# First loads of an eight-core decoder kernel: the first tokens and part of the early weights ahead of everything else

## The edit

`early` is loaded in two parts. The first (identity, vectors, Wq, Wk, head mask: 413 columns, 206.5 KB) and chain a's tokens (128 KB) are issued at once. The tokens of b, c and d, the contexts and the late loads, and on ScalarE's queue the rest of `early`, `fused` and `gru`, are issued when chain a's tokens have landed. Scaling the query bias has a signal of its own, the lambdas wait for the second part, ScalarE's warm-up stands ahead of the second issue, and there are five idle products for eight. The four lists are other ones: in ScalarE's the second `w` stands as entry 28 and not as entry 20. Of the lists, the first lines of three are shown.

```diff
@@ -94,9 +94,10 @@
 }
 
 
-IDLE_PRODUCTS = 8
-EARLY = {"c_ident": 128, "vectors": NV, "L0_attn_Wq": 128, "L0_attn_Wk": 128, "L0_attn_Wv": 128, "L0_attn_bv": 128,
-         "c_hmask": 4, "lambdas": 4 * HD0}
+IDLE_PRODUCTS = 5
+EARLY = {"c_ident": 128, "vectors": NV, "L0_attn_Wq": 128, "L0_attn_Wk": 128, "c_hmask": 4,
+         "lambdas": 4 * HD0, "L0_attn_Wv": 128, "L0_attn_bv": 128}
+N_FIRST = 128 + NV + 2 * 128 + 4
 FUSED = {"L0_xattn_Wk": 128, "L0_xattn_Wq": 128, "L0_xattn_Wv": 128, "L0_attn_Wo": 128, "L0_xattn_gru_wih": 384}
 GRU = {"L0_xattn_gru_whh": 384, "L0_attn_bo": 128}
 LATE = {"L0_ffn_gate_w": NE, "L0_ffn_expert_bias": NE, "c_iota8": NE, "c_peT": 128, "c_kmask": 2 * NCLS,
...
     "pe": (
-        "aaabbabaabwabbccaacabddababcaccbadbacaddbcdcbcbaabcabdcddcbbdaacdbdcdcabbdaaadccdacbbbaaddbdcacabaac"
+        "aaaabbcbcaabcwabbaacabddaccbadacababdbadcbdbcbcababcdacddcdbdabcabdccdadabdbadacccabddbdbbaaccbaadda"
...
     "act": (
-        "waabbaaacbababacdbawabacadccwbcbcbbadbddcwdcdbccaadcdadbwdbadacaabdbbccbbaacaddbcacbdcaccddbddcaacad"
+        "awabcbaaacbabadbacaadabcbacwbwbcbbdbcdadwcdcddbcacacddadwdbbacaaabdbbccdbdbacaaccbdacccabddbcadadcad"
...
     "dve": (
-        "aaawwwabbbwbacwacbdcadbacwbdbwdcaaabaccwdbcbwaadaaabddacwcabbcbababcabdawddbbabbdabcccaccwbcwbdddcdc"
+        "aaawabwbwcbwcwcbacawbaaddcwdbbbdcaaacwabcddbbwaaaabacwddawcbcbbbabaacabdaddwbbadbacbcccbcawcdbddwddb"
...
@@ -195,7 +196,7 @@
         early = sb("early", [128, sum(EARLY.values())])
         n_late = sum(LATE.values()) - LATE["c_vmask"]
         gru, late = sb("gru", [128, sum(GRU.values())]), sb("late", [128, n_late])
-        ident, vcol, wq0, wk0, wv0, bv0, hmask, lam_in = columns(early, EARLY)
+        ident, vcol, wq0, wk0, hmask, lam_in, wv0, bv0 = columns(early, EARLY)
         whh, cb1 = columns(gru, GRU)
         lam_in = lam_in.rearrange("p (i d) -> p i d", i=4)
         mgate, ebias, iota8, peT, kmask, ywq, ywk, ywv, ywo, ybo, fgate, fgb = columns(late, {n: w for n, w in LATE.items() if n != "c_vmask"})
@@ -361,6 +362,7 @@
         SPLIT = ((wup_h[:, 0:1024], wup_l[:, 0:1024], wup[0], 1.0), (wup_h[:, 1024:2048], wup_l[:, 1024:2048], wup[1], 1.0),
                  (wq1_h[:], wq1_l[:], wq1, 1.0), (wk1_h[:], wk1_l[:], wkv1[:, 0:128], D ** -0.5))
 
+        values_loaded, query_bias_set = sem("values_loaded"), sem("query_bias_set")
         early_loaded, fused_loaded, late_loaded = sem("early_loaded"), sem("fused_loaded"), sem("late_loaded")
 
         set_vec = sem("set_vec")
@@ -394,7 +396,9 @@
                 sp.dma_start(ch.cin[:], a["ctx_tok"][:, k * GB:k * GB + GB, :]).then_inc(ch.ctx_loaded, 16)
                 sp.dma_start(ch.cT[:], a["ctx_feat"][:, k * GB:k * GB + GB, :]).then_inc(ch.ctx_loaded, 16)
 
-            for k in range(NCH):
+            load_tokens(0)
+            sp.wait_ge(chains[0].x_loaded, 16)
+            for k in range(1, NCH):
                 load_tokens(k)
             for k in range(NCH):
                 load_context(k)
@@ -886,11 +890,13 @@
         def _(act):
             f = nc.scalar.activation
 
-            act.dma_start(early[:], a["early"]).then_inc(early_loaded, 16)
+            act.dma_start(early[:, 0:N_FIRST], a["early"][:, 0:N_FIRST]).then_inc(early_loaded, 16)
+            act.wait_ge(set_vec, 1)
+            f(warm[:], mhalf[:, 0:1], ACT.Exp)
+            act.wait_ge(chains[0].x_loaded, 16)
+            act.dma_start(early[:, N_FIRST:], a["early"][:, N_FIRST:]).then_inc(values_loaded, 16)
             act.dma_start(fused[:, 0:sum(FUSED.values())], a["fused"]).then_inc(fused_loaded, 16)
             act.dma_start(gru[:], a["gru"]).then_inc(fused_loaded, 16)
-            act.wait_ge(set_vec, 1)
-            f(warm[:], mhalf[:, 0:1], ACT.Exp)
 
             def programs(ch):
                 A, S, B, C = ch.A, ch.S, ch.B, ch.C
@@ -904,7 +910,7 @@
                 def a_q():
                     yield from a_xnT_out(0, ch.a_xnT[:].rearrange("p b t -> p (b t)"))
                     yield
-                    act.wait_ge(set_vec, 2)
+                    act.wait_ge(query_bias_set, 1)
                     act.wait_ge(*A["qk_ps"].at(1))
                     f(ch.qT[:].rearrange("p b t -> p (b t)"), ch.PA[:, 1, 0:GT], ACT.Identity,
                       scale=HD0 ** -0.5, bias=bqs[:]).then_inc(A["qT_r"].sem, 1)
@@ -1711,7 +1717,9 @@
 
                 yield
                 dve.wait_ge(early_loaded, 16)
-                v.tensor_scalar(bqs[:], vcol[:, V_BQ:V_BQ + 1], HD0 ** -0.5, None, ALU.mult)
+                v.tensor_scalar(bqs[:], vcol[:, V_BQ:V_BQ + 1], HD0 ** -0.5, None, ALU.mult).then_inc(query_bias_set, 1)
+                yield
+                dve.wait_ge(values_loaded, 16)
                 v.tensor_tensor(lam_pr[:], lam_in[:, 0::2, :], lam_in[:, 1::2, :], ALU.mult).then_inc(set_vec, 1)
                 v.tensor_scalar(rzb[:, 2:3], vcol[:, V_BHH + 2:V_BHH + 3], 0.5, None, ALU.mult)
                 yield
```

More of the change, by code:

```diff
@@ L114 @@
+        "cacccabdbcdadcbcdbacdabcaadabdcbdbadcbcdaccdbadddacbaadcbabcdbbacbdccadcbdaddabcaabadcbbdcabbcdccaac"
+        "bdaaadabbdcdbbbaccbbacdbacbacbaddbcdddacdbddbcabbbaccbabbcddacadcdbdaacbcdbbdcbdaacbbadcababacbadbaa"
+        "dbababbabccaacbacddaabcdcbcddcbcabddacddacabccdbcdadacdccbddadaadcabcdbcdbcadacdacbdabcdbccbadcaadad"
+        "bdccbcbcbddadadcabaccdcdbdbdaabacdccddcdbbabaaaddccdcababbdcbcdddccddbbcc"
     ),
     "act": (
-        "waabbaaacbababacdbawabacadccwbcbcbbadbddcwdcdbccaadcdadbwdbadacaabdbbccbbaacaddbcacbdcaccddbddcaacad"
@@ L117 @@
-        "abadbcdbcbabcacdacdbddbcdabcaacdabadbbdbcbcaccacbdabdcdbcadadacaabdbdbbccdcabccaaaadaaadcaddbacdbccb"
-        "bcbacccbabdbbcbcdddcbbdcdddbddddabbbbcaabababdaaabbaaccdcdbcbdacadccabdddccbdadbaccadcdabadaccbabbda"
-        "cadcabccdbdddbcbadccdadcdbabadcabdcbcdbcdcd"
+        "awabcbaaacbabadbacaadabcbacwbwbcbbdbcdadwcdcddbcacacddadwdbbacaaabdbbccdbdbacaaccbdacccabddbcadadcad"
+        "baabbdacdcabbcadcdcbddbadacbacadcadbbdbacbcbaccdadcbdbdaadbcaacdabcdbbdbccbcadcdaacadbbdabdbcabbaacb"
@@ L120 @@
+        "bacbdacddadbdbbccddccdaccdcdcddbabbbabcabaadbbaaabbcaabccdcdacdadcbadcddbccaddacbcabdcaadbadbbcacbda"
+        "adcbaccbdcdbddbacdccdadcdbabadcdcbacdbdcdbc"
     ),
     "pool": (
-        "abacbabdabccdaddcbaabcbadccdbadbccddabcdabcdaacbdababaccdbbccdbaaddcdbbacbdacdbacdcdabcdaaabbabbccdd"
-        "ccdd"
+        "abcabadcbdacbadbacdabcbdacdcdabbccddabcdabcdabcdababcdbbaadccbbcddacdacbabadcadbcdcdabcdaaaabddbccdd"
+        "bbcc"
     ),
     "dve": (
-        "aaawwwabbbwbacwacbdcadbacwbdbwdcaaabaccwdbcbwaadaaabddacwcabbcbababcabdawddbbabbdabcccaccwbcwbdddcdc"
@@ L127 @@
[L127 to L131, removed]
@@ L132 @@
-        "dcdcbcbdbdabbcbdbaabbbabbdacdcdcdcddccadcdbcddcdcdccabababbaabdcbbbcbcbccddcddccccdcddddd"
+        "aaawabwbwcbwcwcbacawbaaddcwdbbbdcaaacwabcddbbwaaaabacwddawcbcbbbabaacabdaddwbbadbacbcccbcawcdbddwddb"
+        "cdccabcdddcdaadcaacdbacaadbbbcadcacacbaaabbcbbdbaccdaddaaacccbdaddbdadbdbabcacaacbcadcddbcddbabcbdba"
+        "bccadacacdcbdabdddbbabccaacbaadaccdbddbbcdbbabadcaaccadcacacadadbbadbdbbdabbcbcabaabcaccbdcccbcadcdd"
+        "bdbcbcddbcadaadcabdbbdbcabbdcddcdccddadcbbbcbdbbbbaaababbbcbabbddbbbbbaaaaddaacadaccabcadcdbaaaacbac"
@@ L133 @@
+        "baccbcdbccaabddadbdaabccaddbcaccaacdcdddcdddcbddbcdbbbaccdabcacdacbddadcadcdcbadbadaabbacacbcdcddadc"
+        "aacdbaacadbbdbbcbcccdacaddadabcdbcccacbdabcaddddabadcbcbcdacdabcadadabcadcbdbdacacbadadababaacaadabc"
+        "acdcdcbdbdbacbdbbbbaabdbdabcbdcacdddcadcdcdccacdcdcdacbaaadcbddbdbddcbccdbddcdbbbdbcbccccc"
     ),
```

## What the kernel has to compute

```python
x = x + L0_attn(layernorm(x))            # 8 heads of 16, differential values: out1 - lam * out2
x = x + L0_xattn(layernorm(x), ctx)      # slot attention to ctx: 3 rounds with a GRU cell
x = x + L0_ffn(layernorm(x))             # 8 experts, top 2, squared relu
x = x + L1_attn(layernorm(x))            # 8 heads of 128, causal, one key/value head
x = x + L1_xattn(layernorm(x), ctx)      # 16 heads of 8, strided keys
x = x + L1_ffn(layernorm(x))             # 8 experts, thresholded gates

# the first stage, with Wq, Wk (bias bq, bk), then Wv and the lambdas
q, k, v = h @ Wq + bq, h @ Wk + bk, h @ Wv + bv
lam = exp(sum(lq1 * lk1)) - exp(sum(lq2 * lk2)) + 0.8
```

## The kernel as it stood

| what | value |
|---|---|
| time, median of 3 runs | 299.04 us (298.96 to 299.48) |
| profiled execution: its own time | 299.84 us |
| profiled execution: span of the slowest core (6) | 297.3 us |
| spans of the other cores | 294.1 to 295.6 us |
| granted TensorE clock, core 6 / the others | 0.991 / 0.994 to 1.000 |
| TensorE busy | 279.2 us (94%) |
| VectorE busy | 239.2 us (80%) |
| ScalarE busy | 188.5 us (63%) |
| GpSimd busy | 92.8 us (31%) |

### Profiler output for the unedited kernel

One profiled execution on the slowest core, in us unless ns is written; L12 is line 12 of the kernel. 1 busy time (PEld: TensorE's weight loads), 2 busy tenths in 40 slices (PEclk: granted clock), 3 DMA queues, 4 the chain that ended last, 5 costly groups with the idle time before them and its releaser, 6 DMA issues.

```text
span 297.3 us, 5907 instructions; the slowest of 8 cores (294.1 to 297.3 us)
## 1 busy us (share of the span) xinstructions
PE 279.2 (94%) x1973; PEld 225.7 (76%) x1973; DVE 239.2 (80%) x934; ACT 188.5 (63%) x636; POOL 92.8 (31%) x124
## 2 busy tenths in 40 slices
PE   8898879889999999999999999999999999988994
PEld 4454445557997988999999999899989986655541
DVE  4995599897878888959757998888355699999986
ACT  1286899768898898667631210393698785655553
POOL 0372223555402112115681140032031523001354
PEclk9999799999999999999999999999999999999998
DMA  6994000000000000000000000000000000000001
GB/s 144 283 336 144 1 0 2 1 0 4 0 2 0 3 1 0 2 1 2 0 2 0 3 0 2 0 3 0 3 0 0 3 0 2 1 2 0 1 18 53
DMA packets 3941, 7.61 MB, mean 26 GB/s; under 512 B 447, under 2 KB 2555, under 8 KB 3784
## 3 DMA queue, kind: packets, MB, share of 16 engines
q1 hardware_dynamic: 3480, 6.15, 7.0%
q10 hardware_dynamic: 432, 1.10, 1.4%
HBM read 6.72 MB, written 0.52 MB: 24 GB/s over the span
## 4 chain that ended last, share of the span: by engine, by line
PE 66%; DVE 17%; DMA 5%; SPq 4%; ACT 4%; issue 2%; POOL 1%; ACTq 0%; DVEq 0%
PE PM L642 10%; PE PM L603 5%; PE PM L605 5%; PE PM L604 5%; PE PM L576 5%; DMA fb<-in_L_ffn_expert_b_dram 5%; PE PM L680 4%; PE PM L573 4%; PE PM L700 4%; PE PM L850 3%; DVE b_p L1625 2%; DVE x_mx L1622 2%; SPq L402 2%; DVE x_sum L1631 2%; PE PM L692 2%
## 5 line engine op out<-in xcount | busy, mean ns | idle before, releaser
L642 PE MATMUL PM<-wdn,m_h 128*128 128x128 f32 x256 | 31.1, 275 | 0.0
L1027 ACT ACTIVATE m_h<-PM 128x512 f32<-128x512 f32 x32 | 18.2, 597 | 20.2 <-PE PM L605 19.7
L642 PEld LDWEIGHTS PM<-wdn,m_h 128*128 128x128 f32 x256 | 30.0, 192 | 0.0
L1049 ACT ACTIVATE b_p<-PM,b_nm 128x128 f32<-128x128 f32 x64 | 22.7, 383 | 4.6 <-DVE b_nm L1534 4.6
L1233 POOL TENSOR_TENSOR m_h<-m_h 128x512 f32<-128x512 f32 x16 | 17.7, 1130 | 13.2 <-ACT m_h L1027 13.2
L576 PEld LDWEIGHTS PM<-m_h 77*128 77x128 f32 x144 | 20.2, 191 | 1.4
L576 PE MATMUL PM<-m_h 77*128 77x128 f32 x144 | 20.4, 274 | 0.0
L1040 ACT ACTIVATE m_h<-PM 128x512 f32<-128x512 f32 x16 | 9.4, 614 | 16.6 <-PE PM L605 16.3
L1226 POOL TENSOR_TENSOR b_rstd<-b_ve,mhalf 128x2 f32<-128x2 f32 x8 | 6.9, 859 | 41.3 <-DVE b_ve L1334 41.3
L1220 POOL TENSOR_TENSOR s_rs<-s_ve,mhalf 128x2 f32<-128x2 f32 x12 | 9.2, 765 | 33.5 <-DVE s_ve L1428 33.5
L917 ACT ACTIVATE b_p<-PM,a_nm 128x128 f32<-128x128 f32 x64 | 18.3, 392 | 1.9 <-DVE a_nm L1374 1.9
(11 more groups left out here) (307 smaller groups left out, 884.8 us busy)
## 6 DMA issues: line engine op xcount, KB each, us to landing
staging<-in_L_ffn_w_up_dram SPq DMA_DIRECT2D x2, 512.0 KB
wdn<-in_L_ffn_w_down_dram SPq DMA_DIRECT2D x1, 1024.0 KB
m_h<-in_x_dram SPq DMA_DIRECT2D x4, 128.0 KB, 7.8
staging<-in_L_attn_Wq_dram SPq DMA_DIRECT2D x1, 512.0 KB
wo<-in_L_attn_Wo_dram SPq DMA_DIRECT2D x1, 512.0 KB
fw<-in_L_ffn_expert_w_dram SPq DMA_DIRECT2D x1, 512.0 KB
out_dram<-xc SPq DMA_DIRECT2D x4, 128.0 KB, 1.8
b_p<-in_fused_dram ACTq DMA_DIRECT2D x1, 448.0 KB, 7.6
```

The lines of the kernel that those rows point to most:

```text
L642: last = mm(ch.PB[:, f, (e % 4) * 128:(e % 4) * 128 + 128], ch.m_h[:, 2 * e + k, b * T:b * T + T], wdn[:, 2 * e + k, :], start=(k == 0), s ...
L1027: f(ch.m_hj[:, j, :], ch.PB[:, j % 2, :], ACT.Relu).then_inc(B["relu_r"].sem, 1)
L1049: last = f(ch.b_p[:, j, :], ch.PB[:, h, i * T:i * T + T], ACT.Exp, bias=ch.b_nm[:, j:j + 1], accum_out=ch.b_sum[:, j:j + 1])
```

## Timing with the edit

The edit cost 0.86% of the run time.

| | before | changed |
|---|---|---|
| time, median (lowest to highest) | 299.26 us (298.96 to 299.74, 4 runs) | 302.18 us (301.82 to 302.88, 4 runs) |
| ratio, 95% interval | | 1.0086 [1.0047, 1.0125] |
| profiled execution, slowest core | core 6, 297.3 us | core 3, 300.0 us |
| spans of the other cores | 294.1 to 295.6 us | 296.8 to 298.2 us |
| granted clock by core | 0.991 to 1.000 | 0.987 to 0.991 |

What follows compares the result with a forecast made beforehand. TensorE was taken to bound the steady state (94% busy), loads the first 30 us. Of 2.4 us removed ahead of chain a, 1.6 us was counted: 299.0 - 1.6 = 297.4 us, range 295.6 to 299.4.

Steps and rivals of the forecast that it cites:

- Chain a's statistics start at about 4.1 us, the first transpose at about 6.5 us.: Kernel start: VectorE's memsets, no longer the tokens, set chain a's start, 4.1 us for 6.51; first transpose 6.5 for 8.87.
- the sum's 3.5 us: First loads: 335 KB at 305 GB/s take 1.1 us, with an estimated 2 us of issue and latency, landing near 3.5 us.
- That removes 2.4 us.: Ahead of chain a: its statistics start at 4.11 us instead of 6.51 us, which removes 2.4 us.
- Chains b to d get their tokens no earlier, so of the 2.4 us only part reaches the end: 1.6 us.: Chains b to d: tokens no earlier, so 1.6 us of chain a's 2.4 us comes off the whole time.
- Five idle products end near 5.9 us and don't stand in the way.: TensorE's start: five products instead of eight take about 4.5 us and end before the first transpose at about 6.5 us.
- The last weight load slips by 1.5 to 2 us, and the wait of ScalarE for the late loads vanishes with the new list.: Late loads: last weight load from 28.5 to about 30 us; split eight entries later, so ScalarE's 2.12 us wait vanishes.
- The strongest way to be slower: late weights starve TensorE and its clock drops, as in 30 to 35 us.: Chain a's slot stage: late loads and splits starve TensorE, clock drops, about 300.5 us; slower by over 0.2% had 0.15.

## Afterwards

### Why the prediction was wrong

The forecast was 297.4 us, faster, with 15% for slower; measured were 302.18 us. **The main cause is TensorE's clock.** With the new loads every core of the changed kernel leaves TensorE idle for 1.80 to 3.95 us ahead of 13 us; then the granted clock falls (0.56 over 14 to 20 us on the slowest core, with 0.87 over the six before: 3.4 us lost against full clock, and 1.7 us on each of the other seven). In four executions 29 of 32 cores had a mean clock of 0.993 or less and a mean span of 298.3 us; the two that had 0.997 or more took 295.4 us. Before, 27 of 232 cores had 0.993 or less. Four idle products put into the gap, with all loads and lists as changed, gave 299.58 us, 1.0013 [0.9977, 1.0048] of before, where the changed kernel is at 1.0086 [1.0047, 1.0125], and only 6 of 80 cores had 0.993 or less. A second, smaller part is the new lists, at about 1.1 us. In the profiled executions the median core's span grew by 2.9 us, from 294.9 to 297.8 us; 1.7 us of clock and 1.1 us of lists come close to that. The Trainium skill's page "TensorE: Matmul & The Clock Gate", section "HAM oscillation — how this bites in real kernels", describes this pattern, a wait for loads between bursts of matmuls after which the next burst starts on the lower clock; the trace agrees, with 3.95 us idle for a load and 0.56 after it on the slowest core.

Point by point:

- *Chain a's statistics start at about 4.1 us, the first transpose at about 6.5 us.* Right: 4.13 to 4.17 us, and 6.49 to 7.60 us. The tokens landed later than the sum's 3.5 us, though: at 4.06 us on core 3, so that there they set the start and not VectorE's memsets.
- *That removes 2.4 us.* Too much. It was read from core 6 of the kernel before, where the tokens came at 6.51 us. Over its eight cores the start was at 5.46 us in the median, so 1.3 us were to be had.
- *Chains b to d get their tokens no earlier, so of the 2.4 us only part reaches the end: 1.6 us.* This is the step that failed. I had the late tokens in hand and counted them as a smaller gain, instead of asking what TensorE would do between chain a's key product and the next thing that has landed. Before, all early loads came late but together, and idle products ran until they were there. Now chain a starts alone, has 2 us of work for TensorE, and then chain a's value weights, b's tokens and c's tokens are all still out or stand behind each other in a list. The first value product was at 11.43 us in the median, for 11.07 before: nothing of the earlier start reached it. Where 1.6 us of gain were counted, the runs show 0 to 0.5 us: cores with the new lists and loads and a clock of 0.997 or more took 295.4 us (2 of the changed kernel, 8 with SyncE's loads issued at once) or 295.9 us (17 with chain c moved back), against 295.9 us with the new lists alone. And the clock that the hole costs, 1.7 us on most cores and 3.4 us on the slowest, stood in the sum at nothing.
- *Five idle products end near 5.9 us and don't stand in the way.* Too short by 0.6 to 1.9 us: they took 5.15 to 6.44 us and ended at 6.47 to 7.76 us, so that on the latest core they held the first transpose back to 7.60 us. No run tells what that cost alone. The idle time that mattered came after the first real products, where nothing filled it.
- *The last weight load slips by 1.5 to 2 us, and the wait of ScalarE for the late loads vanishes with the new list.* Right: the slowest core of the changed kernel still loads at 67 GB/s from 29 to 30 us, where the slowest before moved nothing from 28 us on; the first split starts at 31.68 to 35.16 us and no core shows a wait ahead of it, for waits of 1.08 to 2.31 us on seven cores before. But no gain in time can be shown from it: the new lists with all loads as before gave 1.0043 [1.0004, 1.0082]. Even with the clock kept, their cores took 295.9 us against 294.8 us, so the lists, which the sum charged with nothing, cost about 1.1 us by themselves. Where is open; VectorE's busy time in the changed kernel is 244 us for 239.
- *The strongest way to be slower: late weights starve TensorE and its clock drops, as in 30 to 35 us.* The right mechanism in the wrong place. It came at 9 to 12 us, from the first tokens and early weights, on every core and not on one. The later place is real too: with the lists of before on the new loads and the first gap filled, TensorE stood behind the late loads for 1.50 to 2.72 us on three cores whose clock then fell (to 0.55 from 32 to 38 us after 2.50 us). Three others stood for 1.66 to 2.39 us and kept theirs.

Which load ends the gap depends on what stands first, and no single one is its cause. With all of SyncE's loads (tokens, contexts and late weights) issued without waiting for chain a's tokens, the second part of the early weights was in use 2.3 us later, and the time was 301.61 us. With chain c moved behind the value weights the value product came at 8.78 to 10.23 us and no wait above 0.8 us was left on six cores, and yet 35 of 72 cores had a mean clock of 0.993 or less and the time was 302.26 us. One core's clock fell there, to 0.72 over 14 to 20 us, with no wait longer than 0.47 us ahead of it. So not every fall comes from a long wait, and what else it comes from is open. With the lists of before on the new loads, and the pieces for the second part of the early weights moved back, TensorE waited 2.59 to 3.36 us for chain b behind the lambdas: 300.82 us. That the changed kernel's gap costs the clock is shown, by the filling; that a better arrangement of lists and loads could keep the earlier start was not.

The filled kernel isn't faster than the one before although it keeps its clock as well. Its cores at 0.997 or more took 296.5 us, 1.7 us above those before: 1.1 us of lists, and an estimated 0.5 us for fillings that outlast the wait (median of the first value product 11.91 us for 11.43).

### What to carry to other kernels

When a change lets one chain start earlier, write down when each of its next inputs lands, and look for the hole behind its first pieces; a hole that costs little as idle time can still cost a clock that falls after it (here 1.7 us after 1.80 to 2.98 us idle on seven cores, 3.4 us after 3.95 us on the eighth). Where eight cores run and the slowest counts, judge by how many cores lose their clock, not by one core's trace; and read a wait's size from the median core, since the slowest core of a profile overstates what can be gained. A gap can be tested cheaply by filling it with products that nothing needs: if the time falls, the clock was the cost.

### What the runs showed of the hardware

- Cores with a mean clock of 0.993 or less had longer spans than those with 0.997 or more in every kernel that had both: by 2.1 us before (296.9 for 294.8), 1.8 us with the gap filled, 2.9 us changed, 3.1 us with SyncE's loads at once, 3.4 us with the new lists alone.
- Against full clock, seven cores of the changed kernel lost the same 1.7 us from 8 to 20 us, whether their TensorE had stood for 1.80 or 2.98 us, and the eighth lost twice that, 3.4 us, after 3.95 us.
- The length of the wait does not settle whether the clock falls. Idle times of 1.80 to 1.90 us were followed by a fall on cores 0, 4 and 7 of the changed kernel; before, core 1 stood for 1.93 us ahead of 29.58 us and kept 1.00, where core 6 stood for 1.74 us and fell to 0.74; and core 2 before fell to 0.57 over 12 to 16 us with no wait longer than 0.78 us.
- A load of 160 KB issued at 4.08 us, ahead of the other weights on its queue, took 6.76 us on one core, while the DMA engines were 0.99 busy from 8 to 14 us; the same load was in use at 7.03 to 7.63 us on six other cores of the same execution.
